# Taking the units of a TensorE loop two at a time in a cross-attention kernel

## What was changed

TensorE does the work of two units in a new order: both transpositions, both chunks of scores, both value products, and behind them whatever else belongs to the two units. `p_hi` and `p_lo` get a fourth buffer each. The programs of the other engines keep their order.

```
-NP = 3
+NP = 4
...
                 for u in range(UNITS):
-                    turn(b, u)
-                    d = chunk_at(b, u)
-                    if d is not None and not last:
-                        score(b + 1, d)
-                    if UNITS * b + u >= LAG:
-                        weigh(UNITS * b + u - LAG)
+                    if u % 2 == 0:
+                        two = (u, u + 1)
+                        for w in two:
+                            turn(b, w)
+                        for w in two:
+                            d = chunk_at(b, w)
+                            if d is not None and not last:
+                                score(b + 1, d)
+                        for w in two:
+                            if UNITS * b + w >= LAG:
+                                weigh(UNITS * b + w - LAG)
                     if b % 2 == 0 and b and u in PROJECT_AT:
                         project(b // 2 - 1, PROJECT_AT.index(u))
```

## What the kernel has to compute

```
def _L0_xattn_ref(query, key, value, mask, Wq, Wk, Wv, Wo):
    q = jnp.einsum('...i,hio->...ho', query, Wq)
    k = jnp.einsum('...i,hio->...ho', key, Wk)
    v = jnp.einsum('...i,hio->...ho', value, Wv)
    logits = jnp.einsum('...ihj,...khj->...hik', q, k) * scale
    logits = logits + neg_inf[..., None, :, :]
    probs = jax.nn.softmax(logits, axis=-1)
    out = jnp.einsum('...hij,...jhk->...ihk', probs, v)
    out = out.reshape(out.shape[:-2] + (H * DV,))
    return out @ Wo
...
x = x + _L0_xattn_ref(_layernorm(x, axis=-1), ctx_1024, ctx_1024, mask_BxSxS2_bf1, ...)
x = x + _L0_ffn_ref(_layernorm(x, axis=-1), ...)
```

## Baseline

| what | before |
|---|---|
| median of 3 runs | 865.61 us (865.3 to 867.42) |
| the profiled execution | 866.1 us, span 864.3 us, granted TensorE clock 0.998 |
| TensorE matmuls busy | 848.6 us, 98% of the span |
| TensorE weight loads busy | 744.1 us, 86% |
| VectorE busy | 615.3 us, 71% |
| ScalarE busy | 563.5 us, 65% |
| GpSimd busy | 582.4 us, 67% |

### Profiler output for the unedited kernel

The page is one execution under the profiler, slowest core; times in us unless marked ns, Lnnn a source line. Parts: engine busy times, 40 slices in busy tenths (PEclk is TensorE's granted clock), DMA queues, the critical chain, the costliest instruction groups (busy, mean ns, idle before and its releaser), DMA issues. The chain is left out here.

```text
span 864.3 us, 15591 instructions
## 1 busy us (share of the span) xinstructions
PE 848.6 (98%) x5360; PEld 744.1 (86%) x5360; DVE 615.3 (71%) x1720; ACT 563.5 (65%) x1097; POOL 582.4 (67%) x518
## 2 busy tenths in 40 slices
PE   8999999999999999999999999999999999999997
PEld 7689898989898989888988998898989977968796
DVE  6677776777677767687768677777777667677654
ACT  4557675767476757675767576766766677765653
POOL 3856686767677668756875787577757775556554
PEclk9999999999999999999999999999999999999999
DMA  6340322031213031313021302121211040300000
GB/s 218 118 145 19 117 71 65 23 112 30 97 28 116 20 107 28 107 29 108 27 93 34 116 28 77 50 98 47 64 62 48 25 155 1 128 1 1 1 12 11
DMA packets 26771, 57.04 MB, mean 66 GB/s; under 512 B 3461, under 2 KB 20725, under 8 KB 26693
## 3 DMA queue, kind: packets, MB, share of 16 engines
q1 hardware_dynamic: 26692, 56.05, 19.8%
HBM read 55.58 MB, written 0.46 MB: 65 GB/s over the span
## 5 line engine op out<-in xcount | busy, mean ns | idle before, releaser
L1234 DVE TENSOR_TENSOR p_lo<-pT,p_hi 125x512 fp32r<-125x512 f32 (+1 forms) x384 | 239.0, 623 | 163.5 <-ACT p_hi L903 161.4
L903 ACT CAST p_hi<-pT 125x512 fp32r<-125x512 f32 (+1 forms) x384 | 204.1, 534 | 207.6 <-PE pT L516 205.0
L1664 POOL TENSOR_SCALAR p_rows<-p_rows,inv 128x1500 f32<-128x1500 f32 x112 | 170.8, 1526 | 148.9 <-DVE inv L1229 147.4
L1215 DVE CUSTOM_DVE_ANT_0 p_rows<-scores,bias_rows 128x500 f32<-128x500 f32 x336 | 224.6, 669 | 7.5 <-PE scores L505 7.5
L516 PEld LDWEIGHTS pT<-ident,p_rows 128*125 128x125 f32 x1344 | 196.0, 187 | 23.0 <-DVE p_lo L1234 8.5
L516 PE MATMUL pT<-ident,p_rows 128*125 128x128 f32 x1344 | 212.4, 274 | 1.6 <-DVE p_lo L1234 1.6
L1657 POOL TENSOR_SCALAR bias_rows<-raw_mask 128x1500 bf16<-128x1500 uint8 x112 | 162.6, 1452 | 23.4 <-DVE xn L1180 12.4
L894 ACT ACTIVATE p_rows<-p_rows,min_all 128x1500 f32<-128x1500 f32 x112 | 174.1, 1554 | 4.0 <-DVE min_all L1224 4.0
L503 PE MATMUL scores<-kT_hi,q_hi 128*128 128x500 f32 x336 | 158.6, 472 | 2.1 <-DVE kT_lo L1190 1.2
L531 PE MATMUL outT<-p_hi,v_hi 125*128 125x512 f32 (+1 forms) x384 | 147.2, 383 | 0.3 <-DVE p_lo L1234 0.3
L533 PE MATMUL outT<-p_hi,v_lo 125*128 125x512 f32 (+1 forms) x384 | 140.4, 366 | 0.0
(11 more groups left out here) (222 smaller groups left out, 1186.5 us busy)
## 6 DMA issues: line engine op xcount, KB each, us to landing
raw_mask<-in_mask SPq DMA_DIRECT2D x112, 187.5 KB, 2.4
raw_kT<-in_ctxT SPq DMA_DIRECT2D x16, 750.0 KB, 4.3
raw_v<-in_ctx SPq DMA_DIRECT2D x16, 750.0 KB
up_raw<-in_w_up SPq DMA_DIRECT2D x4, 896.0 KB, 4.9
down_raw<-in_w_down SPq DMA_DIRECT2D x4, 448.0 KB, 5.6
w_q<-in_wqT SPq DMA_DIRECT2D x2, 256.0 KB, 3.6
w_k<-in_wkT SPq DMA_DIRECT2D x2, 256.0 KB, 5.1
w_vo<-in_wvT SPq DMA_DIRECT2D x1, 512.0 KB, 4.5
```

The source lines that it names most:

```text
L903: nc.scalar.copy(p_hi[n % NP][:, 0:cols], pT[n % 2][0:KT, 0:cols]).then_inc(s_p_hi, 1)
L1215: nc.vector.tensor_tensor_reduce(out=p_rows[n % SLOTS][:, c * CH:(c + 1) * CH], in0=scores[g % 2][0:TR, 0:CH], in1=bias_rows[mask % MASKS] ...
L1234: nc.vector.tensor_tensor(p_lo[n % NP][:, 0:cols], pT[n % 2][0:KT, 0:cols], p_hi[n % NP][:, 0:cols], ALU.subtract).then_inc(s_p_lo, 1)
L1664: nc.gpsimd.tensor_scalar(p[:], p[:], inv[:, n:n + 1], 1.0, ALU.mult, ALU.mult).then_inc(s_p, 1)
```

## Expected

The prediction took TensorE to bound the loop, its matmuls busy for 98% of the span. Its terms, 7 + 5 + 3 - 5 = 10 us more, gave 874 us, range 862 to 885 us.

## Measured

New time over old: 1.031, so slower.

| | before | with the change |
|---|---|---|
| median of the runs taken side by side | 866.51 us (865.3 to 867.9) | 893.52 us (892.99 to 893.84) |
| ratio, 95% interval | | 1.031 (1.0295 to 1.0326) |
| span of the profiled execution | 864.3 us | 891.4 us |

A forecast was written before the change was run, and what follows sets the result against it.

The forecast's parts named there:

- Pairs save TensorE nothing: TensorE's new order: two units should take about 3.64 us either way, a gain of about 0.
- a hidden cost of changing between fp32 and rounded matmuls: On TensorE: say 0.05 us a change, halved in 192 pairs, gives back 19 us, about 857 us; faster by over 0.3%: 0.17.
- The stalls come where ScalarE rounds both with the fixed work of the first unit in between: Two transpositions end within half a microsecond; ScalarE rounds both around the first unit's fixed work; stalls expected in three places.
- Seven stalls of about 1 us where an even batch element ends, 7 us: Unit 22's query folding stands behind both units; ScalarE reads it before rounding unit 23, then VectorE's split and low part.
- After unit 16, ten stalls of about 0.5 us, 5 us: At unit 16, with an exponential and a second task: about 0.5 us, ten times or so, 5 us.
- The slack of 2.7 us: From the second transposition's end to the next write of its bank, in the half with three tiles: 2.7 us.
- 3 us more in the last batch element: In the last batch element, without scores, about 1 us more at each of three exponentials, 3 us.
- A credit of 5 us for waits of before that these would replace: Of TensorE's 6.3 us of low-part waits in the run's second half, some 5 us are replaced by the new stalls.
- Three places in all: Stalls expected where even batch elements end (7 us), at unit 16 (5 us) and in the last batch element (3 us).
- the theory: Paired transpositions land side by side, the second's PSUM bank frees late, TensorE waits; with transpositions spread again, 866 to 871 us.

## Review

### Why the prediction was wrong

The direction was right and most of the mechanism too, but the predicted 874 us and the range up to 885 us fell short of 893.5 us. The main cause of the 27 us: with the two transpositions of a pair side by side, TensorE asks for the PSUM bank of the second one about 2 us sooner (at the costliest place, units 16 to 19 of an even batch element, 3.4 us after the start of unit 16, where it was 5.5 us), while ScalarE and VectorE still make the low part that frees this bank only after the first unit's fixed work (4.25 us after that start, in both kernels). TensorE, which may not write the bank before, stands still. That is shown from three sides. With the transpositions alone in pairs the kernel took 893.75 us. With TensorE's order left as it is, and ScalarE and VectorE rounding both units before their fixed work, it took 864.65 us. The fourth buffer alone took 867.22 us, as before.

The Trainium skill states in "PSUM — Partial Sum Buffer", section "Engine vs sequencer instructions", that the queues of ScalarE and VectorE are strictly first in, first out. This case's traces agree: at the costliest place the second rounding, whose transposition had been made at 247.3 us, started at 249.65 us, behind an exponential of 1.57 us.

Point by point ("even" and "odd" are batch elements 2 to 14 and 1 to 13):

- *Pairs save TensorE nothing.* Right. A pair without a wait took 3.63 us where two units took 3.64 us, and with sixteen matmuls of the projection 5.37 us where it was 5.40 us. The way to a faster kernel that was named, a hidden cost of changing between fp32 and rounded matmuls that would give back 19 us, does not show here: with the waits taken away, the time is within 2 us of before.
- *The stalls come where ScalarE rounds both with the fixed work of the first unit in between.* Right in part. After unit 16 of even and unit 14 of odd batch elements it was so: with ScalarE alone rounding both first, these places went from 10.7 us to 0.2 us. After unit 22 it was not the rounding that held in the end: the 5.6 us stayed in that run, because VectorE splits the queries, as the prediction had said too, ahead of the second low part.
- *Seven stalls of about 1 us where an even batch element ends, 7 us.* Nearly right: 0.8 us each, 5.6 us.
- *After unit 16, ten stalls of about 0.5 us, 5 us.* This term was mis-sized: after unit 16 of the even batch elements it was 1.0 us in six of seven and 1.7 us in one, 7.7 us in all, and after unit 14 of the odd ones another 3.0 us. Behind unit 16 ScalarE had a copy of 0.37 us and two of 0.60 us together besides the exponential. Behind unit 14 it had two copies out of PSUM (0.54 and 0.23 us), the self-attention's exponential of 0.60 us and one more copy of 0.57 us, and none of the long exponentials. The slack of 2.7 us was counted well (2.6 us in the trace), but the delays behind it were guessed and not added up from ScalarE's rows.
- *3 us more in the last batch element.* 4.7 us.
- *A credit of 5 us for waits of before that these would replace.* This step failed outright. The waits counted were those of TensorE's weight loads. Of their 8.5 us in the whole run, 4.3 us lay in units 8 and 9 of odd batch elements, where TensorE's matmuls ran on meanwhile, and so cost nothing. The other 4.2 us were in the last batch element, and they stayed and grew to 6.6 us. Before that element the matmuls had never stood still for a low part, so there was nothing to give back.
- *Three places in all.* This failed too: apart from the end of the even batch elements it looked at ScalarE alone. VectorE has fixed work as well. In the pair of units 2 and 3 of even batch elements, behind a mask and the self-attention's work of unit 0, it cost 3.9 us. In units 20 and 21 of odd ones, behind a mask of 0.68 us and a reciprocal of 0.90 us of the self-attention in unit 18, it cost 2.7 us. With ScalarE alone mended, the kernel still took 1.7% more than before, and the first of these places grew to 6.8 us.

In sum, 5.6 + 7.7 + 3.0 + 4.7 + 3.9 + 2.7 = 27.6 us in place of 7 + 5 + 3 - 5 = 10 us; the small rest of the places adds to nearly nothing (27.7 us in all between the two traces). The forecast of 874 us has the 10 us added to the profiled span of 864.3 us and not to the median, which makes 1.3 us.

One thing the theory had not foreseen: with the transpositions spread again but the scores still in pairs the kernel took 881.3 us, not 866 to 871. About 5 us of that is the last batch element, which has no scores to spread its transpositions. The other 11 us are the same mechanism at the banks of the scores: VectorE masks a chunk after the low part of its unit, and the second chunk of a pair asks for its bank a value product and a transposition earlier than before. The waits for masks were 20.9 us there, and 3.7 us in the changed kernel, where the second transposition of the pair stands ahead of the scores and has already waited for the low part.

### What to carry to other kernels

When a producer with two buffers is made to deliver two at a time, look at whether the in-order engines that drain them go two at a time as well. Where they don't, whatever stands between their two drains in program order delays the second buffer as before, but the producer asks for it sooner. Before such a change, add up for each unit the fixed work of every draining engine, not of one, and set it against the time until the bank is wanted again. A wait of the weight loads is no credit where the matmuls run on meanwhile. An engine that is 65% busy on average can still be the one that is waited for: ScalarE and VectorE were 65% and 71% busy in the kernel before, and grouping their roundings, with no work taken away, took the changed kernel from 893.5 to 864.7 us.
